# Edge stage of a graph network on one core: one tile of every eighth group is fetched row by row by SyncE

### What is the reference?

```python
w = jax.nn.silu(rbf @ We1 + be1) @ We2 + be2     # rbf: edge_attr_64, 200000 x 64
m = w * (h[src] @ Wlin)                          # 200000 x 128
agg = jax.ops.segment_sum(m, dst, num_segments=h.shape[0])
out = jax.nn.silu(agg @ Wn1 + bn1) @ Wn2 + bn2
return h + out
```

### Which lines change?

In every second turn of the ring (turns 1, 3, ... 47 of 0 to 48) the eighth tile of the turn's last group, that is of groups 7, 15, ... 191, is no longer gathered by GpSimd. SyncE first brings the source numbers of these 24 tiles into one partition. Then, in four chunks of 32 behind four of its edge-attribute loads, it reads 32 numbers into registers and starts one 512-byte DMA per row, to a buffer `aside` of its own. VectorE waits for two more semaphores in such a group and splits the second product, one part of which reads `aside`. The loops of GpSimd, ScalarE, VectorE and SyncE now go over two turns at once. In the last group, only the 3 tiles that hold edges are gathered, not the 5 pad tiles.

```diff
--- before.py
+++ after.py
@@ -46,12 +46,17 @@
 LOW = P // 2
 HIGH = NB * P // LOW
 PAD_DST = NB * P - 1
+ASIDE = U - 1
+PICKS = ITERS // 2
+CHUNK = P // 4
+LAST_TILES = -(-TAIL // P)
 PARTS = 3
 TW = PARTS * HID
 EPS = 1e-5
 assert NB == CHUNKS * CB and NB == BATCHES * RB + 1 and G == ITERS * RING and 0 < FULL_TAIL < U and TAIL % P
 assert NW <= 512 and WC // 2 <= 512 and UNITS % 2 == 0 and U == 8
 assert N_NODES <= PAD_DST
+assert ITERS == 2 * PICKS + 1
 
 
 def gnn_kernel(nc, x, src, dst, edge_attr, W1, b1, W2, b2, We1, be1, We2, be2, Wlin, Wn1, bn1, Wn2, bn2, out):
@@ -177,6 +182,9 @@
         gat_w = part(shared2, 0, RING * U * F)
         gat = gat_w.rearrange("p (s u f) -> p s u f", s=RING, u=U)
         gat_b = gat_w.bitcast(bf16).rearrange("p (s c) -> p s c", s=RING)
+        table_w = table_sb[:, :, :].rearrange("p b c -> p (b c)").bitcast(fp32)
+        aside = table_w[:, 0:F]
+        row_list = part(tmsg_f, 0, PICKS * P, int32)[0:1, :].rearrange("a (k r) -> a k r", r=P)
         ea = part(shared2, RING * U * F, RING * U * RBF).rearrange("p (s c) -> p s c", s=RING)
         HIST_AT = ((pre, HOT), (shared2, CB * F + NC + (CHUNKS - LATE) * CB * F))
         hist_lo = [part(m, at + i * LOW * U // 2, LOW * U // 2, bf16).rearrange("p (q d t) -> p q d t", q=Q, t=T)
@@ -318,6 +326,8 @@
         gcn = [Pass("gcn0"), Pass("gcn1")]
         lin = Pass("lin")
         next_hot = sem("next_hot")
+        list_in = sem("list_in")
+        rows_in = [sem(f"rows_in{i}") for i in range(2)]
         base_in = sem("base_in")
         base_out = sem("base_out")
         ea_loaded = [sem(f"ea_loaded{s}") for s in range(RING)]
@@ -358,6 +368,15 @@
         def bank_rows(n, k, q):
 
             return row_banks[n][2 * k + q // 4][0:1, (q % 4) * P:(q % 4) * P + (G1 if k else P)]
+
+        def fetch_rows(eng, regs, nth, chunk):
+
+            at = chunk * CHUNK
+            eng.load(regs, row_list[:, bass.ds(nth, 1), at:at + CHUNK].rearrange("a k r -> a (k r)"))
+            for n in range(CHUNK):
+                eng.dma_start(aside[at + n:at + n + 1, :],
+                              lin_table[bass.ds(eng.snap(regs[n], min_val=0, max_val=NB * P - 1), 1), :])\
+                   .then_inc(rows_in[chunk // 2], 16)
 
         def group_span(eng, regs, g):
 
@@ -442,13 +461,42 @@
             sp.wait_ge(ea_clean, 1)
             for s in range(RING):
                 load_ea(s, s)
-            with sp.Fori(1, ITERS - 1) as it:
-                for s in range(RING):
-                    sp.wait_ge(ea_turned, it * RING + (s - RING + 1))
-                    load_ea(it * RING + s, s)
+            sp.wait_ge(ln2.stored, 16 * (BATCHES + 1))
+
+            of_picks = src[RING * GE:ITERS * RING * GE - RING * GE].rearrange("(a e) -> a e", a=1)
+            step_of = 2 * RING * GE
+            picked = ((RING - 1) * U + ASIDE) * P
+            whole = of_picks[:, 0:(PICKS - 1) * step_of].rearrange("a (k e) -> a k e", e=step_of)
+            sp.dma_start(row_list[:, 0:PICKS - 1, :], whole[:, :, picked:picked + P]).then_inc(list_in, 16)
+            final = (PICKS - 1) * step_of + picked
+            sp.dma_start(row_list[:, PICKS - 1, :], of_picks[:, final:final + P]).then_inc(list_in, 16)
+            sp.wait_ge(list_in, 32)
+            row_at = [sp.alloc_register(f"row_at{i}") for i in range(CHUNK)]
+
+            def load_turn(it, s, nth=None, chunk=None):
+                sp.wait_ge(ea_turned, it * RING + (s - RING + 1))
+                load_ea(it * RING + s, s)
+                if nth is not None:
+                    fetch_rows(sp, row_at, nth, chunk)
+            for s in range(RING):
+                if s < 2:
+                    load_turn(1, s)
+                else:
+                    load_turn(1, s, 0, s - 2)
+            with sp.Fori(0, PICKS - 1) as i:
+                for s in range(2):
+                    load_turn(i * 2 + 2, s, i, s + 2)
+                for s in range(2, RING):
+                    load_turn(i * 2 + 2, s)
+                for s in range(2):
+                    load_turn(i * 2 + 3, s)
+                for s in range(2, RING):
+                    load_turn(i * 2 + 3, s, i + 1, s - 2)
             for s in range(RING):
                 g = (ITERS - 1) * RING + s
                 sp.wait_ge(ea_turned, g - RING + 1)
+                if s < 2:
+                    fetch_rows(sp, row_at, PICKS - 1, s + 2)
                 if g < G - 1:
                     load_ea(g, s)
                 else:
@@ -492,8 +540,8 @@
             pool.affine_select(out=ident[:, :], in_=ident[:, :], compare_op=ALU.not_equal, fill=1.0, base=0,
                                pattern=[[-1, P]], channel_multiplier=1).then_inc(pool_consts, 1)
 
-            def gather(ps, table, dest, s):
-                for j in range(U):
+            def gather(ps, table, dest, s, tiles=U):
+                for j in range(tiles):
                     pool.indirect_dma_start(
                         out=dest(s, j), out_offset=None, in_=table,
                         in_offset=bass.IndirectOffsetOnAxis(ap=idx[:, s, j:j + 1], axis=0)).then_inc(ps.gathered[s], 16)
@@ -529,7 +577,24 @@
             pool.wait_ge(ln2.out, BATCHES + 1)
             pool.dma_start(rows[:, NB - 1:NB, :], c1[:, 0:1, :]).then_inc(ln2.stored, 16)
             pool.wait_ge(ln2.stored, 16 * (BATCHES + 1))
-            edge_pass(lin, lin_table, lambda s, j: gat[:, s, j, :], msg_ready, 2)
+
+            def linear_rows(s, j):
+                return gat[:, s, j, :]
+
+            def gather_turn(it, tiles):
+                for s in range(RING):
+                    pool.wait_ge(lin.idx_ready, it * RING + (s + 1))
+                    pool.wait_ge(msg_ready, (it * RING + (s - RING + 1)) * 2)
+                    pool.sem_inc(passed, 1)
+                    gather(lin, lin_table, linear_rows, s, tiles if s == RING - 1 else U)
+            for s in range(RING):
+                pool.wait_ge(lin.idx_ready, s + 1)
+                gather(lin, lin_table, linear_rows, s)
+            with pool.Fori(0, PICKS - 1) as i:
+                gather_turn(i * 2 + 1, ASIDE)
+                gather_turn(i * 2 + 2, U)
+            gather_turn(ITERS - 2, ASIDE)
+            gather_turn(ITERS - 1, LAST_TILES)
 
 
         @block.scalar
@@ -607,9 +672,9 @@
                 for s in range(RING):
                     next_idx(ps, s, s)
 
-            def after_gather(ps, it, s):
-
-                act.wait_ge(ps.gathered[s], (it + 1) * (16 * U))
+            def after_gather(ps, it, s, all_in=None):
+
+                act.wait_ge(ps.gathered[s], (it + 1) * (16 * U) if all_in is None else all_in)
                 next_idx(ps, (it + 1) * RING + s, s)
 
 
@@ -730,10 +795,15 @@
 
             first_idx(lin)
             edge_act(0)
-            with act.Fori(0, ITERS - 1) as it:
+            def act_turn(it, all_in):
                 for s in range(RING):
                     edge_act(it * RING + (s + 1))
-                    after_gather(lin, it, s)
+                    after_gather(lin, it, s, all_in if s == RING - 1 else None)
+            act_turn(0, 16 * U)
+            with act.Fori(0, PICKS - 1) as i:
+                act_turn(i * 2 + 1, (i + 1) * (16 * (U + ASIDE)))
+                act_turn(i * 2 + 2, (i + 1) * (16 * (U + ASIDE)) + 16 * U)
+            act_turn(ITERS - 2, PICKS * (16 * (U + ASIDE)))
             for s in range(RING - 1):
                 edge_act((ITERS - 1) * RING + s + 1)
 
@@ -1104,13 +1174,24 @@
             step(dve.tensor_tensor(of_group, of_group, bc(base_ps[:, 0:G], U), ALU.subtract))
             dve.sem_inc(passed, 1)
 
-            def messages(g, turns, s):
+            def messages(g, turns, s, all_in=None, nth=None):
 
                 rows = gat[:, s, :, :].rearrange("p (i h) f -> p h i f", h=2)
-                dve.wait_ge(lin.gathered[s], turns * (16 * U))
+                dve.wait_ge(lin.gathered[s], turns * (16 * U) if all_in is None else all_in)
                 dve.sem_inc(passed, 1)
+                if nth is not None:
+                    for i in range(2):
+                        dve.wait_ge(rows_in[i], nth * (8 * P) + 8 * P)
+                        dve.sem_inc(passed, 1)
                 for h in range(2):
                     dve.wait_ge(w_mm, g * 2 + (h + 1))
+                    if h == 1 and nth is not None:
+                        own = RING - 1
+                        dve.tensor_tensor(msgs[s % 2][:, h, 0:own, :], pb[:, h, 0:own * F].rearrange("p (i f) -> p i f", f=F),
+                                          rows[:, h, 0:own, :], ALU.mult)
+                        dve.tensor_tensor(msgs[s % 2][:, h, own, :], pb[:, h, own * F:RING * F], aside, ALU.mult)\
+                           .then_inc(msg_ready, 1)
+                        continue
 
                     dve.tensor_tensor(msgs[s % 2][:, h, :, :], pb[:, h, :].rearrange("p (i f) -> p i f", f=F),
                                       rows[:, h, :, :], ALU.mult).then_inc(msg_ready, 1)
```

(16 more changed lines are left out.)

### What does the profiler show before the change?

The page is one execution under the profiler, slowest core; times in us unless marked ns, Lnnn a source line. Parts: engine busy times, 40 slices in busy tenths (PEclk is TensorE's granted clock), DMA queues, the critical chain, the costliest instruction groups (busy, mean ns, idle before and its releaser), DMA issues.

```text
span 3517.3 us, 70075 instructions
## 1 busy us (share of the span) xinstructions
PE 2970.2 (84%) x19882; PEld 2165.5 (62%) x19883; DVE 2086.3 (59%) x4759; ACT 959.0 (27%) x2055; POOL 1494.5 (42%) x1601
## 2 busy tenths in 40 slices
PE   6979999999999969978877777778778778777777
PEld 4742456777777769955555555555555555555555
DVE  7999999999999844444443344433444334443333
ACT  5110234455666511122222222122122222122221
POOL 0000000000000000057777777777777777777774
PEclk8989999999999989978788888887788888888888
DMA  2000011222222269833333333333333333333332
GB/s 62 0 0 1 38 56 74 93 93 107 111 111 110 108 267 346 323 79 80 76 80 79 79 77 79 80 79 78 78 80 79 79 79 79 77 79 80 77 76 67
DMA packets 278864, 324.81 MB, mean 92 GB/s; under 512 B 231024, under 2 KB 238345, under 8 KB 266143
## 3 DMA queue, kind: packets, MB, share of 16 engines
q1 hardware_dynamic: 227518, 217.13, 18.6%
q0 software_dynamic: 51168, 106.07, 11.8%
HBM read 238.00 MB, written 85.09 MB: 92 GB/s over the span
## 4 chain that ended last, share of the span: by engine, by line
POOL 41%; PE 35%; issue 17%; DVE 5%; DVEq 1%; POOLq 1%; ACT 0%; DMA 0%; SPq 0%; ACTq 0%
POOL shared L497 41%; PE pb L1294 9%; PE pa L1294 9%; PE pc L1288 6%; PE pd L1288 5%; PE pd L1252 3%; PE pf L1254 1%; PE pb L1379 1%; DVE shared L952 1%; DVE loop L952 1%; PE pb L1506 0%; PE pa L1372 0%; DVEq L952 0%; PE pb L1262 0%; DVE loop L957 0%
## 5 line engine op out<-in xcount | busy, mean ns | idle before, releaser
L497 POOL DMA_INDIRECT shared<-lin_table,idx x1568 | 1479.6, 944 | 479.0 <-issue 477.5
L1115 DVE TENSOR_TENSOR shared<-pb,shared 128x512 f32<-128x512 f32 x392 | 252.4, 686 | 1171.8 <-DMA shared<-lin_table,idx 1171.8
L526 POOL DMA_DIRECT2D lin_table<-c x12 | 9.2, 770 | 1498.9 <-issue 1308.6
L1453 PE MATMUL pb<-we_sb,shared 128*128 128x128 f32 x3136 | 619.8, 359 | 0.0
L1453 PEld LDWEIGHTS pb<-we_sb,shared 128*128 128x128 f32 x3136 | 526.3, 254 | 119.6 <-issue 119.1
L729 ACT ACTIVATE shared<-pa,be_col 128x512 f32<-128x512 f32 x392 | 247.9, 683 | 1101.7 <-PE pa L1442 1101.7
L1449 PE MATMUL pb<-be_parts,ones 3*128 3x512 bf16 x392 | 177.9, 454 | 404.9 <-DVE shared L1115 404.5
L952 DVE TENSOR_SCALAR shared<-col_h,shared 128x784 bf16<-128x784 f16 x1092 | 402.7, 416 | 5.0 <-issue 4.5
L1449 PEld LDWEIGHTS pb<-be_parts,ones 3*128 3x128 bf16 x392 | 36.5, 93 | 467.8 <-issue 451.0
L1442 PE MATMUL pa<-shared,we_sb 64*128 64x512 f32 x784 | 306.8, 870 | 0.7 <-ACT shared L724 0.7
L1294 PE MATMUL pb<-shared,c 128*128 128x392 bf16 x1568 | 304.0, 329 | 1.6 <-DVE shared L952 0.9
(11 more groups left out here) (233 smaller groups left out, 3813.5 us busy)
## 6 DMA issues: line engine op xcount, KB each, us to landing
adjacency<-shared SPq DMA_DIRECT2D x49, 1568.0 KB, 5.6
shared<-adjacency SPq DMA_DIRECT2D x49, 1568.0 KB, 8.4
shared<-in_edge_attr_dram SPq DMA_DIRECT2D x195, 256.0 KB, 3.0
shared<-lin_table,idx POOLq DMA_INDIRECT x1568
lin_table<-c POOLq DMA_DIRECT2D x12, 256.0 KB, 6.9
out_dram<-xr SPq DMA_DIRECT2D x12, 256.0 KB
shared<-in_dst_dram SPq DMA_DIRECT2D x1, 512.0 KB
shared<-in_src_dram SPq DMA_DIRECT2D x1, 512.0 KB
```

Of the source, the lines that this page charges most:

```text
L497: pool.indirect_dma_start(out=dest(s, j), out_offset=None, in_=table, in_offset=bass.IndirectOffsetOnAxis(ap=idx[:, s, j:j + 1], axis=0)). ...
L1115: dve.tensor_tensor(msgs[s % 2][:, h, :, :], pb[:, h, :].rearrange("p (i f) -> p i f", f=F), rows[:, h, :, :], ALU.mult).then_inc(msg_read ...
L1453: last = pe.matmul(pb[:, h, i * F:(i + 1) * F], act_t[:, h, i * P:(i + 1) * P], we2_sb[:, :], start=False, stop=(i == 3))
```

### What were the times without the change?

| | |
|---|---|
| time, median of 3 runs | 3518.19 us (3516.44 to 3519.39) |
| the profiled execution: own time, span | 3519.03 us, 3517.3 us |
| busy: TensorE, VectorE, GpSimd, ScalarE | 84%, 59%, 42%, 27% of the span |
| 2000 to 2500 us: TensorE, GpSimd, VectorE, ScalarE | 393.6, 377.8, 199.0, 102.1 us of 500 |
| chain of waits that ended last | GpSimd L497 41%, TensorE 35%, issue 17% |
| DMA engines, mean busy share from 2000 to 2500 us | 0.33 |

### What was predicted before the run?

The prediction took GpSimd's issue of gathers to bound the edge stage. Picks 30.0 us plus pads 4.4 us made 34.4 us saved, less 1 us for added work: 3485 us, 8 times in 10 between 3479 and 3505.

### What happened to the run time?

The edit saved 1.1% of the run time.

| | before | after |
|---|---|---|
| time, median | 3517.35 us (3516.44 to 3519.39) | 3480.47 us (3478.46 to 3481.33) |
| ratio | | 0.9894, 95% interval 0.9876 to 0.9911 |
| the profiled execution: own time, span | 3519.03, 3517.3 us | 3480.41, 3478.7 us |
| gathers on GpSimd | 1568 | 1539 |
| single-row loads on SyncE | 0 | 3072 |

What follows compares the result with a forecast made beforehand.

Steps and rivals of the forecast that it cites:

- The pace: Edge stage: GpSimd's issue of gathers is the bound, one started each 1.25 us, 10.0 us a group.
- the 24 picked tiles at 30.0 us: Gathers of groups 8n+7 taken off GpSimd: all lie on the path, 24 x 1.25 = 30.0 us saved.
- The pads at 4.4 us: Last group's 5 pad tiles: dropping them saves 4.4 us, not 6.25, bounded by the last products with the second weights.
- 1 us for the list load, waits and fresh code: Allowance for added work: 1 us for loading the list, the waits and fresh code.
- 0.36 us a row, 46 us a pick: SyncE's queue: a single-row load estimated at 0.36 us, a pick at 46 us, 50 us with 8 edge loads.
- The rows come about 30 us early: SyncE's four chunks can start some 80 us ahead of VectorE's product, so rows come about 30 us early.
- GpSimd is up to four groups ahead, so a delay would be absorbed: Edge stage: GpSimd's lead of up to four groups would absorb even a delay of a few microseconds.
- The strongest way to the other side: Over 0.60 us a row, SyncE sets the pace; at 0.70, about 3830 us. Chance of slower by over 0.2%: 0.10.

Runs made afterwards that it cites:

- the fastest kernel: The changed kernel with ScalarE fetching every sixteenth group's eighth tile by rows and SyncE using two buffers in turn, 16 rows a chunk: 3467.93 us.

### Why was the prediction right, and where it was wrong?

The main cause: GpSimd starts one gather each 1.25 us through the whole edge stage, and 29 of its 1568 gathers are gone, 29 x 1.25 = 36.2 us. From the first to the last gather the trace shows 35.6 us less, and the measured gain is 36.9 us (3517.35 to 3480.47 us).

**The pace, and the 24 picked tiles at 30.0 us: right.** With the picks alone and the pads gathered again the kernel took 3487.74 us, 31.2 us less than the kernel before. A gather stayed at 944 ns of busy time while SyncE made its 3072 single-row loads beside it.

**The pads at 4.4 us: right in the mechanism, somewhat too small.** VectorE's last product ended 34.8 us earlier (less the execution's earlier start), and 34.4 had been forecast for picks and pads together. With the pads alone the last product ended 5.8 us earlier, counted in the same way: the last group's matmuls with the second weights, whose end bounded the 4.4, ran in 1.16 us there and not in 2.08. The kernel took 3510.28 us, 8.6 us less than before, with an interval of some 5 to 11 us. Behind the last product TensorE's clock gives a term that the sum had not. In the kernel before, after 6 us of idle time, the last two groups of matmuls took 3.78 and 3.75 us at a granted clock of 0.50; in the changed kernel, after 1.9 us, they took 2.05 and 1.96 us at 1.00. This agrees with the Trainium skill, page "TensorE: Matmul & The Clock Gate", section "What's actually happening", which gives two levels, 1.2 and 2.4 GHz, and the lower one after idle time. But the idle time just before does not decide alone: after the same 1.9 us the first of these groups took 3.63 us in the kernel that leaves out a quarter of the rows, whose time is that of the changed kernel. So how much of the 36.9 us is the clock's stays open; in the two profiled executions it is 3.5 us.

**1 us for the list load, waits and fresh code: about 0.6 us of it seen.** That is by how much the 35.6 us between the first and the last gather fall short of 36.2. Without the term and with the clock the sum would have been 34.4 + 3.5 = 37.9 us against 36.9 us; the interval of the gain, 31 to 44 us, does not tell these apart.

**"0.36 us a row, 46 us a pick": too small.** The load itself took 228 ns as expected. With its register work and what lies between, a row took 0.425 us, and each chunk first reads 32 registers from SBUF, 2.04 us, which I had not counted. The four chunks of a pick with four edge loads cost SyncE 4 x 16.7 = 67 us, where I had 50 with all eight. Of that register read the Trainium skill, page "DMA: Bandwidth & Descriptors", section "Latency and other measured facts", names only a floor of about 600 ns. The traces do not bear that figure out, since a read of one register took 490 ns on SyncE's queue and 325 ns on VectorE's, and they show that the read grows with the registers: 1.15 us for 16, 2.04 us for 32, on SyncE.

**"The rows come about 30 us early": wrong.** I let the first chunk start 80 us ahead of the product, when the last pick's buffer has just been read. It starts 67 us ahead, since its trigger is a transpose of TensorE that comes some 10 us after that, and the last row lands as the product is due. In 11 of 24 picks VectorE's wait even ended with the rows, 67 us in all. That cost nothing, since these waits were no longer than those for gathers: with a quarter of the rows left out they vanished and the time was the same, 3480.13 us.

**"GpSimd is up to four groups ahead, so a delay would be absorbed": wrong for a delay in each round.** With two more rows in each of the four chunks, some 3.4 us a pick, the picks' products came later by that much more in each round, 17.7 us by the sixth pick and 73 us by the 23rd, and only some 8 us were regained at the end. The lead does not help, as SyncE's next round starts only after the late product.

**The strongest way to the other side, given 0.10 and put at over 0.60 us a row: the threshold was wrong.** At 0.425 us a row SyncE's round from pick to pick was already some 78.5 us against the 78.7 us in which GpSimd makes 63 gathers. With the two more rows in each chunk, 6% more, the kernel took 3544.88 us, 26 us more than the kernel before. So the time came out right by luck in this: a balance fell on the right side by less than 1%, and not by the margin that the prediction gave. The limit was not SyncE's capacity: with two buffers in turn and an earlier start the same added rows cost nothing (3480.31 us). (The prediction's price for this rival, 3518 + 24 x 13, also starts from the kernel before and not from the forecast, and its rounds were 14 us too long; by its own figures it would be about 3820 us.)

### What carries over to other kernels?

When one engine's issue sets the pace, an operation moved to an idle queue can be worth its full issue interval; here count times interval came within a few us of the gain. Whether the other queue keeps up is decided by its whole round: the work, register reads included, plus the time in which it may not start because its only buffer is still in use. A producer that runs ahead doesn't absorb a delay that comes back in each round, when that round starts only after the late use. A second buffer, with shorter chunks that start earlier, turned a kernel that stood at the edge into one that had room for 12 tiles more on another queue (3467.93 us, against 3489.12 us with the same tiles moved and one buffer); give the slack before adding the work.

### What was not expected of the hardware?

- A read of registers from SBUF on SyncE's queue took 2.04 us for 32 registers and 1.15 us for 16, about 56 ns for each further one, and 0.49 us for a single one. On ScalarE's queue reads of 10 or 8 took 0.72 to 2.48 us, 1.18 in the median.
- A single-row load of 512 bytes, started from SyncE with a computed address, took 228 ns in the queue and 0.425 us from one to the next; from ScalarE 214 ns.
- 16 matmuls of the same form took 2.05 us at a granted clock of 1.00 and 3.78 us at 0.50, at the end of a stage where TensorE had idled 1.9 and 6 us; but after the same 1.9 us they also took 2.60 us with the pads alone, 3.16 us in the fastest kernel, 3.63 us with a quarter of the rows left out and 3.51 us with two buffers and more rows. What else decides the clock there stayed open.
